# Five of every sixteen quaternion score tiles written to a second PSUM bank

## The chip, the cores and the metric

The kernel runs on one core of a Trainium2 chip. The metric is the device time of one execution in microseconds (us), as the median of several runs; lower is better.

## What is computed

The input x is 4 sequences (batches) of 512 tokens with 128 features. Four sublayers follow one another, each in the form x = x + layernorm(sublayer):

```python
x = x + _layernorm(_L0_attn_ref(_layernorm(x), ...))   # causal attention, 16 heads of 8, relative keys
x = x + _layernorm(_L0_ffn_ref(_layernorm(x), ...))    # gated feed-forward, hidden 384
x = x + _layernorm(_L1_attn_ref(_layernorm(x), ...))   # quaternion attention, 16 heads of 8, no mask
x = x + _layernorm(_L1_ffn_ref(_layernorm(x), ...))    # 8 experts, the 2 best of each token
```

The quaternion attention is the part that the change touches:

```python
scores = jnp.einsum('bthd,bshd->bhts', q_, k_) * scale
...
attn = jax.nn.softmax(scores, axis=-1)
out = jnp.einsum('bhts,bshd->bthd', attn, v_).reshape(B, T, D)
```

## The kernel before

**Rounds and slots.** The program works in six rounds of 64 slots, written out by `plan`. In round r the causal attention of batch r (stage A), the feed-forward of batch r - 1 (stage F) and the quaternion attention of batch r - 2 (stage Q) run side by side. Each engine has one generator for each stage and takes one step of it at each mention in the plan. So the order of the instructions on every engine is fixed: within a slot TensorE takes the Q step ahead of the A step, while ScalarE and VectorE take the A step ahead of the Q step; F, N (the norm and the router behind the quaternion attention) and the rest come last in the slot. Rounds 2 and 3 are the **mixed rounds**, with a causal and a quaternion attention at once. Round 2 runs the quaternion attention of batch 0 from 222 to 360 us of the span, round 3 that of batch 1 from 360 to 490 us. In rounds 4 and 5 (490 to 720 us) no causal attention is left.

**A quaternion score tile.** A batch has 64 of them, one in each slot, numbered i = 0 to 63 here. For tile i, TensorE (line 1821) makes one 128x512 matmul of 128 keys against 512 queries of one head into a PSUM bank, then ScalarE (line 975, "late<-ps") turns it into exponentials, 0.60 us each. In slots with i % 4 = 1 a group of value matmuls follows the score on TensorE (line 1836). In the mixed rounds `quat_banks` gives one bank, QS_BANK = 6, so TensorE waits at each tile for the exponentials of the tile before it. In rounds 4 and 5 it gives two banks, 6 and 0.

**The causal attention beside it.** It has 32 steps n for a batch, one in two slots. In slot 2n TensorE transposes the probabilities of step n (line 1680, in `transpose_probs`); in slot 2n + 1 ScalarE copies these transposes out of PSUM (line 815, in `copy_pT`) and makes the exponentials of step n + 1 (line 901), and TensorE makes the scores of step n + 2 (lines 1655 to 1665, in `scores`), which wait for that copy. VectorE takes the row maxima (line 1257) behind each score group, ahead of its steps of the feed-forward.

**The bank of the causal value sums.** AM = 4 takes the causal value sums (line 1693, `weigh_values`) of 128 queries every 16 slots, in the first slot of the sixteen. VectorE copies them out, TensorE turns them back into the same bank two slots on (line 1700), VectorE divides, TensorE transposes the result into it again four slots on (line 1710), and ScalarE copies that out in slot 5 (`copy_attnT`, semaphore `attnT_ready`). From there to the next sixteen slots the bank holds nothing.

Of the kernel before, what the change touches and what calls it, by code (L numbers as in the profile page):

```python
# [16 lines left out]
def build_sandwich(nc, X, Wq, bq, Wk, bk, Wv, bv, Wo, bo, rel_key, w_gate, w_up, w_down,  # L17
# [4 lines left out]
    ACT = mybir.ActivationFunctionType  # L22
    AXX = mybir.AxisListType.X

    B, S, E = X.shape
    P = 128
# [8 lines left out]
    SPT = P // QS  # L35
# [21 lines left out]
    SLOTS = 2 * GH  # L57
# [4 lines left out]
    AM, QV, QS_BANK, B7 = 4, 5, 6, 7  # L62
# [13 lines left out]
    def plan(quat_first=False):  # L76
# [4 lines left out]
        def put(r, first, stage, b, n, every=1):  # L81
            if 0 <= b < B:
                for k in range(n):
                    other[r * SL + first + k * every].append((stage, b))

        for r in range(B + 2):
# [3 lines left out]
            if a < B:  # L90
                put(r, 2, "R", a, 1)
                put(r, 14, "R", a, 1)
                put(r, 30, "R", a, 1)
            put(r, 0, "A", a - 1, 6)
# [14 lines left out]
            if a + 1 < B:  # L109
                put(r, 41, "H", a + 1, 2, 2)  # L110
                put(r, 47, "H", a + 1, 10)
                put(r, 52, "R", a + 1, 1)
            for slot in (54, 57, 60, SL - 1):
# [64 lines left out]
    def take(stages, quat_first=False):  # L178

        begun = {}  # L180
        for stage, b in plan(quat_first):
            if stage in stages:
                if (stage, b) not in begun:
                    begun[stage, b] = stages[stage](b)
                next(begun[stage, b], None)

    ctx = ExitStack()
    with ctx:
# [5 lines left out]
        def sem(name):  # L194
            return ctx.enter_context(nc.semaphore(name))
# [76 lines left out]
        head_probs = late[:, 0:SLOTS * S].rearrange("p (a s) -> p a s", a=SLOTS)  # L272
# [19 lines left out]
        with ExitStack() as shared:  # L292
            k_parts = shared.enter_context(nc.sbuf_tensor("k_parts", [P, HG, S], f32r))
            q_heads = shared.enter_context(nc.sbuf_tensor("q_heads", [P, 2, GH, S], f32r))
# [60 lines left out]
        ps = ctx.enter_context(nc.psum_tensor("ps", [P, 8, 512], f32))  # L355
# [47 lines left out]
        attnT_ready = Signal(sem("attnT_ready"), T)  # L403
# [10 lines left out]
        e2_ready = Signal(sem("e2_ready"), NCH)  # L414
# [40 lines left out]
        MATS = [qW, kW, vW, oW]  # L455
        QBIAS = [qb, kb, vb, ob]

        def quat_banks(b):
            return [QS_BANK] if b + 2 < B else [QS_BANK, 0]

        def down_bank(e, half):

# [5 lines left out]
        def _(sp):  # L468
# [148 lines left out]
            def all_experts(b):  # L617
                for _ in range(4 * NE + 1):
# [3 lines left out]

            take({"H": head, "R": relative, "W": weights, "S": spread, "Q": quat, "X": by_expert, "C": sums,
                  "D": all_experts})
# [3 lines left out]
        def _(pool):  # L628
# [149 lines left out]

            take({"R": relative, "A": attention, "W": weights, "N": norm, "X": by_expert, "C": sums})

# [32 lines left out]
        def _(act):  # L813
# [153 lines left out]
                yield  # L967

            def quat(b):
                banks = quat_banks(b)  # L970
                for i in range(NCH):
                    act.wait_ge(s2_ready.sem, s2_ready.at(b, i + 1))
                    if b * NCH + i >= SLOTS:
                        act.wait_ge(av2_ps.sem, av2_ps.at(b, i // GH - 1))
                    nc.scalar.activation(head_probs[:, i % SLOTS, :], ps[:, banks[i % len(banks)], :], ACT.Exp  # L975
                                         ).then_inc(e2_ready.sem, 1)
                    yield

# [49 lines left out]
            def all_experts(b):  # L1028
# [16 lines left out]
                for e in range(1, NE):  # L1045
                    for half in range(2):
                        gelus(e, half)
                        yield
                        yield

            take({"I": distances, "H": head, "W": weights, "A": attention, "F": ffn, "Q": quat, "N": norm, "X": by_expert,
                  "D": all_experts})

# [469 lines left out]
        def _(pe):  # L1523
            mm = nc.tensor.matmul
# [159 lines left out]
            def weigh_values(b, t):  # L1684
                pe.wait_ge(pT_first.sem, pT_first.at(b, (t + 1) * SPT))
                pe.wait_ge(pT_second.sem, pT_second.at(b, (t + 1) * SPT))
                if b * T + t:
                    pe.wait_ge(attnT_ready.sem, attnT_ready.at(b, t))
                for k in range(HG):
                    for c in range(t + 1):  # L1690
                        for g in range(GH):
                            h = k * GH + g
                            last = mm(ps[32 * g:32 * g + D + 1, AM, k * P:(k + 1) * P],  # L1693
                                      v_two[:, b % 2, c, h, :], probsT[:, h // HO, c, h % HO::HO, :],
                                      start=(c == 0), stop=(c == t))
                last.then_inc(av_ps.sem, 1)

            def turn_out(bank, src):
                for k in range(4):
                    last = nc.tensor.transpose(ps[:, bank, k * P:(k + 1) * P], src[:, k * P:(k + 1) * P], ident[:])  # L1700
                return last

            def attention(b):
# [15 lines left out]
                for n in range(NST):  # L1719
                    t = n // SPT - 1  # L1720
                    if t >= 0 and n % SPT == 0:
                        weigh_values(b, t)
                    transpose_probs(b, n)
                    if t >= 0:
                        if n % SPT == 1:
                            turn_tile(t)
                        if n % SPT == 2:
                            attn_T(t)
                    yield
                    if n + 2 < NST:  # L1730
                        scores(b, n + 2)
                    yield
                weigh_values(b, T - 1)
                yield
                yield
# [66 lines left out]
                yield  # L1802

            def quat(b):
                banks = quat_banks(b)
                R = len(banks)
                pe.wait_ge(b7_free, fill_no["F", b, 35] + 1)
                if b >= 1:
                    pe.wait_ge(e2_ready.sem, e2_ready.at(b, 0))
                if R > 1:  # L1810
                    pe.wait_ge(pT_first.sem, pT_first.at(B, 0))
                    pe.wait_ge(pT_second.sem, pT_second.at(B, 0))
                for i in range(NCH + 5):
                    hg, kc, g = i // (KC * GH), i // GH % KC, i % GH
                    if i < NCH:
                        if i % (KC * GH) == 0:
                            pe.wait_ge(k_spread[hg].sem, k_spread[hg].at(b + 1, 0))
                            pe.wait_ge(q_spread[hg].sem, q_spread[hg].at(b + 1, 0))
                        if i >= R:
                            pe.wait_ge(e2_ready.sem, e2_ready.at(b, i - R + 1))  # L1820
                        mm(ps[:, banks[i % R], :], k_parts[:, hg, kc * P:(kc + 1) * P], q_heads[:, hg % 2, g, :],  # L1821
                           start=True, stop=True).then_inc(s2_ready.sem, 1)
                    if 5 <= i < NCH + 5 and i % GH == 1:
                        values(b, (i - 5) // GH)
                    if i >= 19 and (i - 19) % (KC * GH) == 0:
                        pe.wait_ge(outT2_ready.sem, outT2_ready.at(b, (i - 19) // (KC * GH) + 1))
                        turn_out(QV, outT2).then_inc(turned2_ps.sem, 1)
                    yield

            def values(b, j):  # L1830
                hg, kc = j // KC, j % KC
                pe.wait_ge(e2_ready.sem, e2_ready.at(b, GH * (j + 1)))
                if kc == 0 and b + hg:
                    pe.wait_ge(attn2_ready.sem, attn2_ready.at(b, hg))
                for g in range(GH):
                    last = mm(ps[32 * g:32 * g + D + 1, QV, :], v2_two[:, b % 2, kc, hg * GH + g, :],  # L1836
                              head_probs[:, (GH * j + g) % SLOTS, :], start=(kc == 0), stop=(kc == KC - 1))
                last.then_inc(av2_ps.sem, 1)
# [75 lines left out]
            def all_experts(b):  # L1914
# [40 lines left out]
                for e in range(NE):  # L1955
                    for half in range(2):
# [4 lines left out]
                        yield  # L1961

            take({"H": head, "W": weights, "A": attention, "F": ffn, "Q": quat, "N": norm,
                  "X": by_expert, "D": all_experts},
                 quat_first=True)
# [26 lines left out]
```

## Time and profile before

| | |
|---|---|
| time, median of 3 runs (lowest, highest) | 828.93 us (826.94, 829.10) |
| the profiled execution: its time, its span | 829.26 us, 827.1 us |
| mean granted clock of TensorE | 0.958 of full speed |
| busy share of the span: TensorE matmul, VectorE, ScalarE, GpSimd | 86%, 50%, 59%, 22% |

The span runs from the first to the last instruction of the program; 2.2 us of the time lie outside it. All positions below are microseconds from the start of the span. An engine is busy while an instruction of it runs; the ends of matmuls are modelled, so that a matmul that follows another without a pause starts a little before the recorded end of the one before it.

### The profile page before, as it was taken

Reading aid. Unit: us, or ns where it says so; the run is one execution under the profiler, and the core shown is the slowest. Engines: PE = TensorE matmul, PEld = TensorE weight load, DVE = VectorE, ACT = ScalarE, POOL = GpSimd, SP = SyncE. Lnnn points to the kernel's source line nnn. Section 1 sums busy time; section 2 is a strip of 40 time slices with the busy share of each in tenths; the row PEclk is TensorE's granted clock in tenths of the full one; section 3 lists DMA queues with packets and bytes.
Section 4 is the critical chain, followed back from the end, with each engine's and each line's share of the span. In section 5 each row is a group of like instructions: output and inputs, shape, how many; then the busy total and the mean of one; then the engine's idle time right before and its main releaser. Section 6 shows DMA issues by size and latency. Waiting matters only on the chain. (4 is left out here: it accounts for less than half of the span.)

```text
span 827.1 us, 20028 instructions
## 1 busy us (share of the span) xinstructions
PE 714.4 (86%) x7633; PEld 491.1 (59%) x7633; DVE 415.5 (50%) x1391; ACT 487.8 (59%) x1075; POOL 178.9 (22%) x307
## 2 busy tenths in 40 slices
PE   5779998999889999888999986888896879689996
PEld 3557775666645656655566653465662657367875
DVE  3344626484254384225355566474775655561147
ACT  3465575476667587766858754548653556455531
POOL 7100120000100000010100005033316287044430
PEclk9998999999899999999999999989997999989998
DMA  4610310000600100421000322000331021111110
GB/s 118 213 15 5 158 8 6 5 2 15 182 6 17 17 2 1 135 67 17 3 17 2 108 73 75 20 20 23 122 97 52 23 74 47 29 36 36 36 45 26
DMA packets 72354, 40.36 MB, mean 49 GB/s; under 512 B 42726, under 2 KB 62140, under 8 KB 72132
## 3 DMA queue, kind: packets, MB, share of 16 engines
q1 hardware_dynamic: 70468, 35.81, 15.6%
q0 software_dynamic: 1536, 3.15, 1.3%
q8 instruction: 61, 1.00, 0.5%
q14 instruction: 33, 0.27, 0.1%
q10 hardware_dynamic: 256, 0.13, 0.1%
HBM read 20.98 MB, written 17.96 MB: 47 GB/s over the span
## 5 line engine op out<-in xcount | busy, mean ns | idle before, releaser
L975 ACT ACTIVATE late<-ps 128x512 f32<-128x512 f32 x256 | 150.8, 604 | 133.7 <-PE ps L1821 132.0
L1257 DVE TENSOR_REDUCE neg_max<-ps 128x2 f32<-128x32 f32 (+31 forms) x128 | 90.3, 706 | 158.3 <-PE ps L1665 153.3
L1821 PE MATMUL ps<-q_heads,k_parts 128*128 128x512 f32 x256 | 131.1, 530 | 15.5 <-ACT late L975 12.6
L815 ACT ACTIVATE probsT<-ps 128x128 f32<-128x128 f32 (+3 forms) x271 | 103.1, 429 | 68.2 <-PE ps L1680 48.3
L901 ACT ACTIVATE probs<-ps,neg_max 128x16 f32<-128x16 f32 (+31 forms) x256 | 110.3, 493 | 15.9 <-DVE neg_max L1257 15.3
L1680 PE MATMUL ps<-ident,probs 128*128 128x128 f32 x640 | 97.5, 283 | 11.0 <-ACT probs L901 10.7
L679 POOL TENSOR_TENSOR q_wide<-qT,eighth_mask 128x1024 f32<-128x1024 f32 x16 | 31.3, 1956 | 285.2 <-PE ps L1665 159.5
L1680 PEld LDWEIGHTS ps<-ident,probs 128*128 128x128 f32 x640 | 75.9, 143 | 28.3 <-ACT probs L901 15.8
L1821 PEld LDWEIGHTS ps<-q_heads,k_parts 128*128 128x128 f32 x256 | 47.9, 195 | 66.2 <-ACT late L975 42.8
L1836 PE MATMUL ps<-late,v_two 128*9 128x512 f32 x512 | 70.8, 627 | 9.6 <-DVE late L1243 7.9
L1658 PE MATMUL ps<-kT_two,q_wide 64*64 64x262 f32 (+16 forms) x1024 | 74.3, 356 | 4.2 <-DMA q_rel<-q_by_token 2.3
L1661 PE MATMUL ps<-toep,q_rel 64*64 64x262 f32 (+16 forms) x1024 | 71.4, 341 | 0.0
L752 POOL COPY probsT<-w1T 128x512 f32 x45 | 28.8, 641 | 136.1 <-DVE probsT L1445 74.9
L1909 PE MATMUL ps<-probsT 128*128 128x128 f32 x360 | 50.3, 285 | 1.1 <-DVE probsT L1445 1.1
L1897 PEld LDWEIGHTS ps<-probsT 128*128 128x128 f32 x360 | 49.2, 202 | 3.0 <-issue 1.4
L1658 PEld LDWEIGHTS ps<-kT_two,q_wide 64*64 64x64 f32 x1024 | 32.7, 140 | 30.4 <-issue 22.8
L1897 PE MATMUL ps<-probsT 128*128 128x128 f32 x360 | 50.2, 285 | 0.0
L1909 PEld LDWEIGHTS ps<-probsT 128*128 128x128 f32 x360 | 46.4, 201 | 3.3 <-issue 3.2
L725 POOL DMA_INDIRECT x_by_expert<-xn,row_no x24 | 23.4, 974 | 107.7 <-DVE row_no L1408 101.6
L1661 PEld LDWEIGHTS ps<-toep,q_rel 64*64 64x64 f32 x1024 | 41.2, 141 | 8.6 <-issue 1.0
L1693 PE MATMUL ps<-probsT,v_two 128*9 128x128 f32 x1280 | 41.1, 286 | 0.3 <-issue 0.3
L1035 ACT ACTIVATE late<-ps,b1T 128x512 f32<-128x512 f32 x32 | 22.0, 688 | 29.7 <-PE ps L1920 29.7
(274 smaller groups left out, 1144.9 us busy)
## 6 DMA issues: line engine op xcount, KB each, us to landing
k_parts<-k_half SPq DMA_DIRECT2D x16, 256.0 KB, 3.1
q_parts<-q_half SPq DMA_DIRECT2D x16, 256.0 KB, 3.8
k_parts<-k_parts SPq DMA_DIRECT2D x16, 256.0 KB, 3.0
q_heads<-q_parts SPq DMA_DIRECT2D x64, 64.0 KB, 1.9
x_by_expert<-q_heads SPq DMA_DIRECT2D x3, 960.0 KB, 5.8
probsT<-x_by_expert SPq DMA_DIRECT2D x45, 64.0 KB, 1.8
y_by_expert<-probsT SPq DMA_DIRECT2D x45, 64.0 KB, 1.5
q_rel<-q_by_token SPq DMA_DIRECT2D x128, 8.0 KB, 2.4
```

Source lines behind the costliest of these rows:

```text
L815: return nc.scalar.activation(o, i, ACT.Copy)
L901: nc.scalar.activation(probs[:, k, 0:L], ps[:, k, 0:L], ACT.Exp, bias=neg_max[:, n % 4, o:o + 1]).then_inc(exp_ready.sem, 1)
L975: nc.scalar.activation(head_probs[:, i % SLOTS, :], ps[:, banks[i % len(banks)], :], ACT.Exp).then_inc(e2_ready.sem, 1)
L1257: nc.vector.tensor_reduce(neg_max[:, n % 4, :], ps[:, k:k + OCT, 0:QS * (n + 1)], axis=AXX, op=ALU.max, negate=True).then_inc(max_ready.se ...
L1658: mm(bank[:, nears[z]:ends[z]], q_wide[rows, t % 2, blocks[z], :, :], kT[rows, nears[z]:ends[z]], start=(not nears[z]), stop=False, skip_g ...
L1661: mm(bank[:, nears[z]:ends[z]], q_rel[rows, t % 2, blocks[z], :, :], toep[rows, S - ends[z] + nears[z]:S], start=False, stop=False, skip_g ...
L1680: last = nc.tensor.transpose(ps[:, turned_bank(b, n, o), c * P:(c + 1) * P], probs[:, k, c * P:(c + 1) * P], ident[:])
L1693: last = mm(ps[32 * g:32 * g + D + 1, AM, k * P:(k + 1) * P], v_two[:, b % 2, c, h, :], probsT[:, h // HO, c, h % HO::HO, :], start=(c == ...
L1821: mm(ps[:, banks[i % R], :], k_parts[:, hg, kc * P:(kc + 1) * P], q_heads[:, hg % 2, g, :], start=True, stop=True).then_inc(s2_ready.sem, 1)
L1836: last = mm(ps[32 * g:32 * g + D + 1, QV, :], v2_two[:, b % 2, kc, hg * GH + g, :], head_probs[:, (GH * j + g) % SLOTS, :], start=(kc == 0 ...
L1897: last = mm(ps[:, 1 + m % 2, k * P:(k + 1) * P], wc[:, m % 4, k * P:(k + 1) * P], xgT[:, m % 2, :], start=(b == BY_GELU), stop=True, skip_ ...
L1909: last = mm(ps[:, AM, 0:P], hb[:, n % 3, m * P:(m + 1) * P], wc[:, (b * NT + n) % 4, W1 + m * P:W1 + (m + 1) * P], start=(m == 0), stop=(m ...
```

## The change

Tiles i % 16 = 6, 8, 10, 12 and 14 of the mixed rounds go to bank AM, the eleven others stay in bank 6. Each tile now waits for the exponentials of the last tile in its own bank, which `bank_before` finds: that is tile i - 2 for i % 16 = 7 to 15, tile i - 1 for i % 16 = 0 to 5, and for i % 16 = 6 no tile nearby. Tile i % 16 = 6, the first in AM, also waits until ScalarE has copied the causal result out of it. `weigh_values` of the mixed rounds waits for the exponentials of tile i % 16 = 14. ScalarE reads each tile from its bank. Rounds 4 and 5 keep their two banks and their order; no instruction but waits is added, and no engine's order changes.

```diff
-        def quat_banks(b):
-            return [QS_BANK] if b + 2 < B else [QS_BANK, 0]
+        AM_IDLE = range(6, 2 * SPT, 2)
+
+        def in_am(b, i):
+
+            return b + 2 < B and i % (2 * SPT) in AM_IDLE
+
+        def quat_bank(b, i):
+            if b + 2 < B:
+                return AM if in_am(b, i) else QS_BANK
+            return (QS_BANK, 0)[i % 2]
+
+        def bank_before(b, i):
+
+            return next((k for k in range(i - 1, -1, -1) if quat_bank(b, k) == quat_bank(b, i)), -1)
...
-                    nc.scalar.activation(head_probs[:, i % SLOTS, :], ps[:, banks[i % len(banks)], :], ACT.Exp
+                    nc.scalar.activation(head_probs[:, i % SLOTS, :], ps[:, quat_bank(b, i), :], ACT.Exp
...
                 if b * T + t:
                     pe.wait_ge(attnT_ready.sem, attnT_ready.at(b, t))
+                if b >= 2:
+                    pe.wait_ge(e2_ready.sem, e2_ready.at(b - 2, 2 * SPT * (t + 1) - 1))
...
-                        if i >= R:
-                            pe.wait_ge(e2_ready.sem, e2_ready.at(b, i - R + 1))
-                        mm(ps[:, banks[i % R], :], k_parts[:, hg, kc * P:(kc + 1) * P], q_heads[:, hg % 2, g, :],
+                        if bank_before(b, i) >= 0:
+                            pe.wait_ge(e2_ready.sem, e2_ready.at(b, bank_before(b, i) + 1))
+                        if in_am(b, i) and not in_am(b, i - 2):
+                            pe.wait_ge(attnT_ready.sem, attnT_ready.at(b + 2, i // (2 * SPT)))
+                        mm(ps[:, quat_bank(b, i), :], k_parts[:, hg, kc * P:(kc + 1) * P], q_heads[:, hg % 2, g, :],
                            start=True, stop=True).then_inc(s2_ready.sem, 1)
```

## Rows read from the trace of the kernel before

**Rows 1.** Page, part 1 (busy us, share, instructions), part 5 (busy, mean ns | idle before).

```profile
PE 714.4 (86%) x7633; PEld 491.1 (59%) x7633; DVE 415.5 (50%) x1391; ACT 487.8 (59%) x1075; POOL 178.9 (22%) x307
...
L1680 PE MATMUL ps<-ident,probs 128*128 128x128 f32 x640 | 97.5, 283 | 11.0 <-ACT probs L901 10.7
```

**Rows 2.** Stages: stretch, length, busy us (instructions) by engine, granted clock, DMA share, GB/s.

```profile
238.00:252.00 14.00, 11.02 (x156) 5.92 (x158) 11.27 (x51) 9.01 (x28) 1.96 (x1) 1.00 0.12 16
...
372.00:388.00 16.00, 13.89 (x160) 7.72 (x150) 8.66 (x47) 10.18 (x31) 1.95 (x1) 0.89 0.07 5
```

**Rows 3.** TensorE's waits from 222 to 490 us: total us, times, longest us.

```profile
PE ps L1821 <- ACT late L975: 8.4, 20, 1.1
PE ps L1655 <- ACT probsT L815: 5.2, 8, 1.7
```

**Rows 4.** Timeline of round 2, tiles 9 to 15: start, us, engine, line; in brackets idle before.

```profile
240.70 1.05 PE L1836 MATMUL ps<-late,v_two 128*9 128x512 f32 x8
...
242.09 0.21 PE L1665 MATMUL ps<-ahead_mask,ahead_pick 64*64 64x16 bf16 x4
...
242.23 0.50 PE L1821 MATMUL ps<-q_heads,k_parts 128*128 128x512 f32 x1
...
242.43 0.39 DVE L1257 TENSOR_REDUCE neg_max<-ps 128x2 f32<-128x224 f32 x1 [0.81 <-PE ps L1665]
...
243.42 0.50 PE L1821 MATMUL ps<-q_heads,k_parts 128*128 128x512 f32 x1 [0.47 <-ACT late L975]
...
243.85 0.21 PEld L1658 LDWEIGHTS ps<-kT_two,q_wide 64*64 64x64 f32 x8 [0.24 <-ACT probsT L815]
...
244.74 0.50 PE L1821 MATMUL ps<-q_heads,k_parts 128*128 128x512 f32 x1 [0.21 <-ACT late L975]
...
245.92 0.50 PE L1821 MATMUL ps<-q_heads,k_parts 128*128 128x512 f32 x1 [0.47 <-ACT late L975]
...
249.34 0.45 DVE L1257 TENSOR_REDUCE neg_max<-ps 128x2 f32<-128x288 f32 x1
...
249.83 0.65 ACT L901 ACTIVATE probs<-ps,neg_max 128x144 f32<-128x144 f32 x2 [0.36 <-DVE neg_max L1257]
```

**Rows 5.** Timeline of round 3, tiles 6 to 14.

```profile
371.22 0.31 ACT L815 ACTIVATE attnT<-ps 128x128 f32<-128x128 f32 x1
...
372.04 0.51 PE L1821 MATMUL ps<-q_heads,k_parts 128*128 128x512 f32 x1
...
374.49 0.50 PE L1821 MATMUL ps<-q_heads,k_parts 128*128 128x512 f32 x1 [0.26 <-ACT late L975]
...
380.56 0.51 PE L1821 MATMUL ps<-q_heads,k_parts 128*128 128x512 f32 x1 [0.20 <-ACT late L975]
...
381.76 0.69 PE L1821 MATMUL ps<-q_heads,k_parts 128*128 128x512 f32 x1 [0.47 <-ACT late L975]
...
382.37 1.90 PE L1836 MATMUL ps<-late,v_two 128*9 128x512 f32 x8
```

**Rows 6.** Timeline of the last slots of round 2 (tile 62).

```profile
354.78 1.05 PE L1836 MATMUL ps<-late,v_two 128*9 128x512 f32 x8
...
356.29 0.63 ACT L975 ACTIVATE late<-ps 128x512 f32<-128x512 f32 x1
356.97 0.51 PE L1821 MATMUL ps<-q_heads,k_parts 128*128 128x512 f32 x1 [1.14 <-ACT late L975]
...
357.51 0.60 ACT L975 ACTIVATE late<-ps 128x512 f32<-128x512 f32 x1 [0.59 <-PE ps L1821]
```

**Rows 7.** Timeline of the last slots of round 3 (tile 62).

```profile
487.47 0.51 PE L1821 MATMUL ps<-q_heads,k_parts 128*128 128x512 f32 x1 [0.64 <-ACT late L975]
...
488.01 0.60 ACT L975 ACTIVATE late<-ps 128x512 f32<-128x512 f32 x1 [0.59 <-PE ps L1821]
```

**Rows 8.** Timeline of TensorE in the middle of round 3 (before tile 41).

```profile
436.64 0.82 PE L1680 MATMUL ps<-ident,probs 128*128 128x128 f32 x6
437.49 0.50 PE L1821 MATMUL ps<-q_heads,k_parts 128*128 128x512 f32 x1
```

More of the change, by code:

```diff
@@ L969, in quat @@
             def quat(b):
-                banks = quat_banks(b)
                 for i in range(NCH):
@@ L1804, in quat @@
             def quat(b):
-                banks = quat_banks(b)
-                R = len(banks)
                 pe.wait_ge(b7_free, fill_no["F", b, 35] + 1)
@@ L1809, in quat @@
                     pe.wait_ge(e2_ready.sem, e2_ready.at(b, 0))
-                if R > 1:
+                if b + 2 >= B:
                     pe.wait_ge(pT_first.sem, pT_first.at(B, 0))
```

## The prediction

> **What bounds the kernel now.** I read the page first: TensorE has a matmul in flight 86% of the span, no other engine more than 59% [rows 1]. So the time is TensorE's work plus the pauses that others force on it, and the question is how long it waits for ScalarE's exponentials in the mixed rounds. The view of waits gives the answer in total: from 222 to 490 us TensorE stood idle ahead of a quaternion score 8.4 us, 20 times, until "ACT late" let it go [rows 3]. That is all there is to win by this route, and part of it lies in tiles that the change leaves alone. Second in that list are the causal scores, which wait 5.2 us for ScalarE's copy of the transposes; the change doesn't touch this wait, but time freed just ahead of it lands in it.
>
> Then the stages. The pauses sit in the first 16 slots of each mixed round, where the causal rows are short and TensorE has little else: 11.02 us busy of 14 in round 2, 13.89 of 16 in round 3 [rows 2]. VectorE is busy 11.27 of 14 in round 2 there, 8.66 of 16 in round 3 [rows 2]; that will matter.
>
> Last the timeline, for the price of one wait. An exponential that ends at 356.92 (356.29 + 0.63) lets the next score begin at 356.97, and its own exponential begins at 357.51 [rows 6]. So the loop over one bank is 0.05 + 0.54 + 0.60 = 1.19 us for a tile, and ScalarE is idle for 0.59 of it unless it has other work. Two banks take the 0.05 + 0.54 out where TensorE could have issued the score earlier, and only there.
>
> **The change part by part.**
>
> *Idle before a score counts too little.* A score that nothing holds begins before the modelled end of its predecessor: the one at 242.23 is 0.07 ahead of 242.30 (242.09 + 0.21) [rows 4]. Behind transposes the overlap is larger, an estimate: one is recorded with 0.28 us [rows 1], six in a row with 0.82 [rows 8], so they start (0.82 - 0.28) / 5 = 0.11 apart, and what follows the last one may start 0.28 - 0.11 = 0.17 before its recorded end. So a wait behind causal scores costs its idle time plus 0.07, one behind transposes its idle time plus 0.17.
>
> *Round 2, tiles 8 to 15.* Even tiles follow the causal scores, odd ones the transposes. Held are tiles 8 and 12 (about 0.2 us idle each; 0.21 for tile 12) and 9, 11, 13 and 15 (0.47 each); 10 and 14 are not [rows 4]. Behind tiles 9 and 13 come value matmuls and then scores, all TensorE work in a row, so the whole 0.47 + 0.17 is won, twice: 1.28. Behind 11 and 15 come causal scores that wait for ScalarE's copy (the weight load at 243.85 [rows 4]); their 0.47 moves into that wait and wins nothing. Tiles 8 and 12: 2 x (0.2 + 0.07) = 0.54. TensorE could win 1.8. But VectorE is next: it has one pause of 0.81 us, ahead of the maxima at 242.43, then no pause until the maxima at 249.34, and for these ScalarE's exponentials wait at 249.83 [rows 4]. So the stretch can shrink by VectorE's pause and no more: **0.8 us**. Below it I allow 0.4 (if only one odd tile's gain arrives), above it 1.1.
>
> *Round 3, tiles 8 to 15.* The same pattern, with tile 9 not held because the projection of the feed-forward stands ahead of it. Tiles 8 and 12 give 0.26 + 0.07 and 0.20 + 0.07, tile 13 gives 0.47 + 0.17 and has the values behind it [rows 5]: 0.33 + 0.27 + 0.64 = **1.2 us**. VectorE has slack here [rows 2]. Bounds 0.6 and 1.4.
>
> *The last slots of each round.* At tile 62 the causal attention has no further scores, so TensorE waits 1.14 us in round 2 and 0.64 in round 3 for the exponentials of tile 61 [rows 6, 7]. With tile 62 in AM the score is there when ScalarE ends tile 61, and ScalarE goes on at 356.92 in place of 357.51. The last causal copy, tile 63, the first scores and the exponentials of the next round follow on ScalarE one behind another. So ScalarE's idle 0.59 is the price, not TensorE's 1.14: 2 x 0.59 = **1.2 us** [rows 6, 7]. Bounds 0.6 (one of them hidden by the next round's start) and 1.2.
>
> *The three later sixteens of each round.* The causal rows are long, and TensorE reaches the even tiles about when the bank is free. Tile 41 of round 3 is the dearest: it begins at 437.49, behind the transposes' modelled end at 437.46 (436.64 + 0.82) [rows 8], where 0.2 earlier is possible, and it has values behind it. Eleven other tiles, of i % 16 = 8, 9, 10, 12, 13 and 14, begin right behind the exponential and would begin about 0.05 earlier (the release above): 0.55; one more gives 0.1. Odd tiles without values, only lengthen the wait for the copy. Together **0.9 us**, bounds 0 and 1.5.
>
> *The new waits.* At i % 16 = 6 TensorE waits for the copy of the causal result. Queued behind it are the transposes, the next score and all else of TensorE, so it would be costly if it held. At the start of round 3 that copy ends at 371.53 (371.22 + 0.31) and tile 6 begins at 372.04 [rows 5]: 0.5 us of cover; later in the round the copy stands ahead of tile 5's exponentials on ScalarE, for which the kernel now waits at that place. If the cover went, each would cost up to the 0.31 us of the copy. The wait in `weigh_values` is for an exponential two tiles back, which TensorE's own score in that slot already waited beyond. Cost of both: nothing; there is no row of a wait that is already met, so I bound the 16 of them by 0 and 16 x 0.05 = 0.8 us (the release above). No wait becomes a later one than before, no DMA moves past another, and SyncE's and GpSimd's queues are as they were.
>
> **The sum.** 0.8 + 1.2 + 1.2 + 0.9 = 4.1 us, half of the 8.4 that the view of waits allows. Against the profiled execution's 829.3 us that is 825.2; its time lies 0.3 above the median, so 824.9 from the median. I say **825.0**.
>
> What speaks for the route in general: the trace shows the loop over one bank and the pauses. The Trainium skill (Perfetto Trace Analysis, Matmuls) has the rule that independent matmul groups should rotate through different PSUM banks, so that the evacuation of one lies beside the matmuls of the next. Taken alone, it would free all 8.4 us and give 820.9; the rows of VectorE's full stretch and of the copy waits are why I don't go there.
>
> **The rivals.**
>
> *The waits only change their names (within 0.3%).* TensorE arrives earlier and waits for the causal copies, for VectorE's maxima or for the feed-forward's bank instead. For it: the 5.2 us before causal scores, the odd tiles 11 and 15, and VectorE without pause in round 2 [rows 3, 4]. Against it: in tiles 9 and 13 TensorE has 2 us of its own work behind the pause. If only ScalarE's own pauses at the round ends come off, the gain is 1.2, 828.1 us. The page TensorE: Matmul & The Clock Gate of the Trainium skill (HAM oscillation) reports a kernel in which PSUM double-buffering "gave no further gain"; by it the time would be that of this rival or none at all, 828 to 829. Chance 0.25, with 0.03 more for a change that does nothing at all because its effect stops at tile 16, where one bank is used again: 829.
>
> *The clock stays up (faster still).* In round 3 the stretch 372 to 388 was granted 0.89 of full clock [rows 2]: 0.11 x 16 = 1.8 us of full-speed work, about 3.5 us at 1.2 GHz. The fall came right behind these pauses; the value group at 382.37 took 1.90 us where the one at 240.70 took 1.05 [rows 4, 5]. If TensorE, now busier before it, keeps 2.4 GHz, another 0.9 (that group alone) to 1.8 us come off: 825.0 - 1.3 = 823.7. Chance 0.15.
>
> *The clock falls more often (slower).* Place: the light first sixteens and rounds 4 and 5, where TensorE works in bursts. Each fall like the one at 382 costs 0.9 to 1.8 us. It decides from five additional falls on: 825.0 + 5 x 1.3 = 831.5, over the 831.4 where slower begins. The Trainium skill (TensorE: Matmul & The Clock Gate, A second HAM failure mode: psum-queue depth-cycling) tells of a kernel whose clock oscillated while it cycled through PSUM banks; here the change removes small pauses and adds none, so I give it little. Chance 0.05.
>
> **How the numbers follow.** The forecast (gain 2.5 to 5.5 us) has 0.52, clock up 0.15, names changed or nothing 0.28, clock down 0.05. A measurement of this kernel can tell about 0.3%, 2.5 us, from no change; faster is below 826.4, slower above 831.4. That makes faster 0.67, same 0.28, slower 0.05. The terms' lower ends sum to 0.4 + 0.6 + 0.6 + 0 - 0.8 = 0.8 us and the upper to 1.1 + 1.4 + 1.2 + 1.5 = 5.2. The range leaves out the last of each: 822.8 (upper ends with the clock up: 829.3 - 5.2 - 1.3) to 828.2 (ScalarE's round ends alone).
>
> **What would show it.** TensorE's idle time ahead of line 1821 until "ACT late" falls from 8.4 us to 3 or 4 between the same slots, all of it in tiles 0 to 7 of each sixteen; in tiles 9 and 13 it is gone. ScalarE begins tile 62 right behind tile 61, with no 0.59 ahead. The maxima of step 8 in round 2 still follow VectorE's own work without pause. Idle ahead of line 1655 and 1658 until "ACT probsT" grows by 1 to 2 us. Round 2 gets shorter by about 1.7 us (0.8 + 0.6 + 0.3), round 3 by about 2.4, rounds 4 and 5 by nothing. The forecast is wrong if the two rounds shrink by less than 2.5 together, or if the time after 490 us grows by what they gave.

## The result and the profile after

The changed kernel takes 822.2 us in the median of 12 runs (821.4 to 825.5), the kernel before 828.0 in as many beside it (824.3 to 834.1). The ratio is 0.9938, with a 95% interval of 0.9921 to 0.9956: faster by 0.6%, where 825.0 against 828.9, 0.5%, was forecast. Timed once more on another occasion (below), the ratio was 0.9964 (0.9940 to 0.9989), so the size of the gain in the times is known only roughly, 3 to 6 us. The profiled execution took 821.6 us, with a span of 819.4.

TensorE's waits in the same slots, rounds 2 and 3 (in the changed kernel 222 to 484 us); to be read against [rows 3], with line 1834 for 1821, 986 for 975, 827 for 815 and 1666 and 1669 for 1655 and 1658:

```profile
PE ps L1666 <- ACT probsT L827: 6.3, 9, 1.8
PE ps L1669 <- ACT probsT L827: 4.7, 10, 0.7
PE ps L1834 <- ACT late L986: 3.3, 6, 1.7
```

The wait for the exponentials fell from 8.4 to 3.3 us. The longest that is left, 1.73 us, stands ahead of tile 16 of round 2, where the kernel before waited 0.71:

```profile
251.12 0.47 PE L1821 MATMUL ps<-q_heads,k_parts 128*128 128x512 f32 x1 [0.71 <-ACT late L975]
```

The causal scores wait 11.0 us for the copy of the transposes, 4.5 more than before (5.2 and 1.3). So much of the idle time changed its name, and the question is how much was won.

The timeline of round 2, tiles 11 to 16, against [rows 4]:

```profile
241.63 0.39 DVE L1268 TENSOR_REDUCE neg_max<-ps 128x2 f32<-128x224 f32 x1
241.69 0.48 PE L1834 MATMUL ps<-q_heads,k_parts 128*128 128x512 f32 x1
...
242.83 0.45 PE L1669 MATMUL ps<-kT_two,q_wide 64*64 64x120 f32 x8 [0.66 <-ACT probsT L827]
...
243.69 1.96 POOL L691 TENSOR_TENSOR q_wide<-qT,eighth_mask 128x1024 f32<-128x1024 f32 x1 [20.33 <-PE ps L1676]
...
243.91 0.48 PE L1834 MATMUL ps<-q_heads,k_parts 128*128 128x512 f32 x1
...
244.81 0.86 DVE L1127 TENSOR_SCALAR root<-moments 128x4 f32<-128x4 f32 x1
...
248.33 0.85 DVE L1268 TENSOR_REDUCE neg_max<-ps 128x2 f32<-128x288 f32 x2
...
248.81 0.65 ACT L913 ACTIVATE probs<-ps,neg_max 128x144 f32<-128x144 f32 x2 [1.38 <-DVE neg_max L1268]
...
250.09 0.47 PE L1834 MATMUL ps<-q_heads,k_parts 128*128 128x512 f32 x1 [1.73 <-ACT late L986]
```

Tiles 11 and 13 begin with no pause ahead of them (0.47 each before). Behind tile 11 the scores now stand 0.66 us for the copy: its gain went there. Tile 13 begins 2.0 us earlier than before (243.91 for 245.92), but the maxima only 1.0 earlier (248.33 for 249.34), with VectorE busy without a pause since 239. TensorE gives the other microsecond back ahead of tile 16, where its wait grew by 1.02.

The end of round 2, against [rows 6]:

```profile
354.51 0.51 PE L1834 MATMUL ps<-q_heads,k_parts 128*128 128x512 f32 x1
...
355.12 1.11 ACT L986 ACTIVATE late<-ps 128x512 f32<-128x512 f32 x2
```

Tile 62 lies ready 0.6 us before ScalarE comes to it, and the exponentials of tiles 61 and 62 take 1.11 us as a pair, where before one took 0.63, then came 0.59 of pause, then the other.

The stages of the first sixteen of each round, against [rows 2] (columns as there):

```profile
238.00:251.00 13.00, 9.95 (x156) 5.86 (x158) 10.97 (x51) 9.11 (x27) 1.96 (x1) 1.00 0.14 19
369.60:383.10 13.50, 11.61 (x162) 7.31 (x150) 8.39 (x45) 10.04 (x31) 1.96 (x1) 1.00 0.05 4
```

Round 2 does its work in 13 us in place of 14, VectorE 84% busy. In round 3 the clock was granted in full, where the kernel before had 0.89 in the profiled execution.

**Where the time went.** The order on each engine is fixed, so the same exponentials can be compared across kernels. The table gives the time from the start of one tile's exponentials to another's, from one traced execution of each kernel (us). The kernels of the other columns are those of the experiments below:

| stretch | before | changed | waits_only | first16 | only62 | middle | odd |
|---|---|---|---|---|---|---|---|
| round 2, tile 4 to 17 | 20.27 | 19.27 | 20.25 | 19.93 | 20.27 | 20.24 | 18.87 |
| round 2, tile 17 to 61 | 102.21 | 102.06 | 102.17 | 103.15 | 102.22 | 102.04 | 102.04 |
| round 2, tile 61 to 63 | 2.67 | 1.91 | 2.67 | 2.67 | 1.91 | 2.66 | 1.91 |
| round 3, tile 0 to 4 | 9.35 | 8.84 | 9.02 | 9.59 | 8.83 | 10.07 | 9.06 |
| round 3, tile 4 to 17 | 21.46 | 18.89 | 19.88 | 18.90 | 19.91 | 19.88 | 18.61 |
| round 3, tile 17 to 61 | 95.79 | 95.39 | 95.76 | 95.81 | 95.81 | 95.36 | 95.28 |
| round 3, tile 61 to 63 | 2.68 | 1.91 | 2.68 | 2.68 | 1.91 | 2.68 | 1.91 |
| round 4, tile 0 to tile 0 of round 5 | 123.80 | 122.11 | 122.11 | 122.07 | 123.02 | 124.59 | 123.62 |

Of the 7.7 us by which the two profiled spans differ, 1.00 + 0.15 + 0.76 come from round 2, 0.40 + 0.77 from round 3 outside its first sixteen, and 1.0 of the 2.57 from that first sixteen (19.88 to 19.91 is what it takes in the three kernels of the table with the old pauses and the clock up). That is 4.1 us (4.08). The passages from tile 63 to the next tile 0 give 0.05 back each, so 4.0. The other 3.7 are not in the terms of the banks: 1.6 us for the clock near 382, 0.5 in tiles 0 to 4 of round 3, where the value sums broke off for a moment in some executions and not in others, and 1.7 in round 4, whose order the change doesn't touch (round 5 gave 0.1 back). Round 4 alone took 122.11 us in this execution of the changed kernel and 124.57 in the other one that was traced (changed_again).

### The profile page after: what moved, and what is told of

The parts are those of the page before. It is cut to its first block and busy times, and to the rows that moved or that the text cites. A ratio compares the mean times of both kernels' runs of the same rounds, so it can differ in the third digit from the quotient of the medians.

```text
span 819.4 us, 20042 instructions
## 1 busy us (share of the span) xinstructions
PE 705.7 (86%) x7633; PEld 488.6 (60%) x7633; DVE 414.9 (51%) x1391; ACT 487.5 (59%) x1075; POOL 178.5 (22%) x307
```

## The experiments

The first four take the change apart.

**The waits alone (waits_only).**

```diff
             if b + 2 < B:
-                return AM if in_am(b, i) else QS_BANK
+                return QS_BANK
```

> All score tiles of the mixed rounds stay in bank 6, but the new waits of the change are there (four for the causal copy and four ahead of the value sums in each of the two rounds). Theory (the waits are met before TensorE reaches them): the time of the kernel before, within 0.5 us. Rival (each wait costs an issue of its own, my upper bound of 0.05 us each): 0.8 us slower.

Measured: 826.4 us (824.5 to 829.7), ratio 0.9981 (0.9962 to 0.9999). Not slower, and by the table no stretch of the mixed rounds is longer than before: 20.25 for 20.27, 102.17 for 102.21. The 16 waits cost nothing that a stretch shows, and the rival with 0.8 us falls. The median is 1.7 us lower than that of the kernel before, more than the 0.5 I expected, though no such gain stands in the stretches between tiles 4 and 63. The mean granted clock of these runs was 0.962, of the kernel before beside them 0.960. A ratio of 0.998 is therefore no proof of a gain here.

**The first sixteen of each round (first16).**

```diff
-            return b + 2 < B and i % (2 * SPT) in AM_IDLE
+            return b + 2 < B and i % (2 * SPT) in AM_IDLE and i < 2 * SPT
```

> Bank 4 is used in the first sixteen tiles of each mixed round alone. Theory from the two traces: 1.0 us less in each round, 2.0 us in all, and on top of it what the clock gives where it no longer falls near 382 us of the span (1.6 us in the traced execution). Rival (my terms as forecast): 0.8 and 1.2 us. Rival (waits only change their names): nothing, and the odd tiles' pause reappears ahead of tile 16.

Measured: 827.9 us (823.7 to 834.2), ratio 1.0002 (0.9975 to 1.0029). The time shows no gain, the trace does. Round 3 needs 18.90 us from tile 4 to 17, just as in the changed kernel. Round 2 needs 16.81 us from tile 4 to 16, the same as the changed kernel, where the kernel before needs 17.81. Right behind tile 16 the clock fell in this execution, which adds 0.66 us up to tile 17 (19.93 for 19.27) and 0.9 behind it:

```profile
238.00:258.00 20.00, 16.94 (x220) 10.40 (x219) 12.78 (x54) 13.08 (x39) 1.96 (x1) 0.91 0.12 19
```

The granted clock is 0.91 of full over these 20 us. Round 5 took 2 us longer than elsewhere as well (103.6 for 101.6). The mean granted clock of its 12 runs was 0.957, of the kernel before beside it 0.960. So the theory's 1.0 holds in both rounds, the time alone couldn't have told, and whether the change itself brings such falls is taken up below.

**Tile 62 of each round (only62).**

```diff
-            return b + 2 < B and i % (2 * SPT) in AM_IDLE
+            return b + 2 < B and i == NCH - 2
```

> Bank 4 is used for tile 62 of each mixed round alone. Theory: ScalarE goes from tile 61 to tile 62 without its pause of 0.59 us, and in the overlapped way in which it goes on when the next input lies ready, 0.12 more: 0.71 to 0.77 us in each round, 1.5 us in all. Forecast's term: 1.2 us. Rival (the next round's start hides it): 0.8 or less. The clock near 382 us should still fall, since the pauses in the first sixteen tiles of round 3 are there.

Measured: 825.9 us (824.4 to 829.1), ratio 0.9979 (0.9960 to 0.9998), 1.7 us less, which is no more than the waits alone showed, so the time proves nothing here. The table has 1.91 for 2.67 and 2.68 at both round ends: 1.53 together, as the theory said and more than the forecast's 1.2. It decides against the rival. One part of the expectation failed: the clock did not fall in the first sixteen of round 3, although the old pauses stand there. Nor did it with the waits alone, whose row for the stretch that had 0.89 in the kernel before is

```profile
372.00:388.00 16.00, 13.87 (x194) 8.38 (x184) 9.94 (x51) 10.72 (x32) 1.96 (x1) 1.00 0.10 13
```

**Tiles 16 to 61 (middle).**

```diff
-            return b + 2 < B and i % (2 * SPT) in AM_IDLE
+            return b + 2 < B and i % (2 * SPT) in AM_IDLE and 2 * SPT <= i < NCH - 2
```

> Bank 4 is used for tiles 16 to 61 of each mixed round, not for the first sixteen nor for tile 62. Theory from the two traces: 0.14 us in round 2 and 0.40 in round 3, 0.5 us in all. Forecast's term: 0.9 us. Rival (long causal rows hide all of it): nothing.

Measured: 828.5 us (825.1 to 829.8), ratio 0.9999 (0.9980 to 1.0018): nothing that the time can tell. In the table 0.17 and 0.43 us are won between tiles 17 and 61, 0.6 together.

So the parts add up: 1.0 + 1.0, 1.5 and 0.6 make 4.1, and the 0.1 lost between the rounds leaves 4.0. Each part's stretch is within 0.03 us of its stretch in the whole where the clock is level.

**VectorE's chain shortened, in the kernel before (cut_before) and in the changed one (cut_after).** The same edit in both:

```diff
-                step(nc.vector.tensor_tensor(out=z, in0=z, in1=v, op=ALU.mult))
-                step(nc.vector.scalar_tensor_tensor(out=z, in0=z, scalar=-1.25 / c, in1=z,
-                                                    op0=ALU.add, op1=ALU.mult))
+                if not short:
+                    step(nc.vector.tensor_tensor(out=z, in0=z, in1=v, op=ALU.mult))
+                    step(nc.vector.scalar_tensor_tensor(out=z, in0=z, scalar=-1.25 / c, in1=z,
+                                                        op0=ALU.add, op1=ALU.mult))
...
-                root_of(moments, rstd[:])
+                root_of(moments, rstd[:], short=(no == turn_no["F", 1, 5]))
```

and two more of the steps likewise.

> The kernel before, with four of the nine small VectorE steps (0.20 us each, 0.8 us in all) left out of the second square root of the feed-forward in round 2 (the result of that root is cruder for it). They lie between the maxima of steps 7 and 8 of the causal attention. Theory (VectorE sets the pace of the first sixteen of round 2 only once the change has freed TensorE): the stretch from tile 4 to tile 17 shrinks from 20.27 us by 0.36, the pause that ScalarE has there for VectorE's maxima. Rival (VectorE doesn't bound there at all): nothing.

> The changed kernel with the same four VectorE steps left out in round 2. Theory: the stretch from tile 4 to tile 17 shrinks from 19.27 us by nearly all of the 0.8 us, as VectorE is without a pause there and TensorE stands 1.73 us ahead of tile 16. Rival (ScalarE or the clock holds it): 0.4 or less. Round 3, where nothing is left out, keeps its 18.89 us between the same tiles.

One execution of each was taken (826.2 and 821.8 us), so only the stretches count. Measured from tile 4 to 17 of round 2: before 20.27 to 19.80, 0.47 less; changed 19.27 to 18.48, 0.79 less, all of the four steps. The wait ahead of tile 16 shrank with it:

```profile
248.62 0.65 ACT L913 ACTIVATE probs<-ps,neg_max 128x144 f32<-128x144 f32 x2 [0.59 <-DVE neg_max L1270]
...
249.91 0.47 PE L1836 MATMUL ps<-q_heads,k_parts 128*128 128x512 f32 x1 [0.95 <-ACT late L986]
```

0.95 in place of 1.73 us, and ScalarE waits 0.59 for the maxima in place of 1.38. Round 3 has 18.89 as before. In the changed kernel all of the 0.8 us taken from VectorE comes off the stretch, so VectorE sets its pace; in the kernel before only the first 0.47 did (0.36 expected). This is the cap that the forecast named.

**The odd tiles in bank 4 (odd).** The changed kernel leaves tile 16 in the bank of tile 15, which is the last of its sixteen.

```diff
-        AM_IDLE = range(6, 2 * SPT, 2)
+        AM_IDLE = range(7, 2 * SPT, 2)
...
-                    pe.wait_ge(e2_ready.sem, e2_ready.at(b - 2, 2 * SPT * (t + 1) - 1))
+                    pe.wait_ge(e2_ready.sem, e2_ready.at(b - 2, 2 * SPT * (t + 1)))
```

> The odd tiles 7, 9, 11, 13, 15 of each sixteen go to bank 4 in place of 6, 8, 10, 12, 14; the value sums then wait for the exponentials of tile 15. Tile 16, in bank 6, no longer waits for those of tile 15, for which TensorE stands 1.73 us in round 2 and 0.24 in round 3. Theory: the score of tile 16 and its exponentials move ahead of that wait: 0.4 to 0.5 us less in each first sixteen, 0.1 later, about 1 us in all against the changed kernel. Rival (the value sums wait for tile 15 just the same and take back all of it): nothing.

Measured: 823.3 us (822.9 to 825.6), ratio 0.9941 (0.9917 to 0.9964). The table shows 18.87 for 19.27 and 18.61 for 18.89: 0.40 and 0.28 less (0.4 to 0.5 each expected), and 0.11 in the later tiles of round 3. Tile 16 goes ahead of the wait, and the value sums stand in its place:

```profile
249.62 0.50 PE L1834 MATMUL ps<-q_heads,k_parts 128*128 128x512 f32 x1
...
250.68 1.08 ACT L986 ACTIVATE late<-ps 128x512 f32<-128x512 f32 x2
251.43 1.06 PE L1706 MATMUL ps<-probsT,v_two 128*9 128x128 f32 x32 [1.30 <-ACT late L986]
```

ScalarE makes the exponentials of tiles 15 and 16 as a pair. The rival falls in the trace, and the gain of 0.8 us lies under what the times tell.

**Tile 0 freed as well (odd_free).**

```diff
-                    pe.wait_ge(e2_ready.sem, e2_ready.at(b, 0))
+                    pe.wait_ge(e2_ready.sem, e2_ready.at(b, 0 if b == LAST else -1))
```

> As the kernel with the odd tiles, and in rounds 3 and 4 tile 0 waits for the exponentials of tile 62 of the batch before in place of tile 63, which lies in the other bank now. TensorE stands 1.3 us ahead of tile 0 of round 4 in the changed kernel. Theory: 0.4 us less at the start of round 4 and up to 0.3 at that of round 3, beyond the gain of the odd tiles. Rival: the value sums behind tile 0 wait for tile 63 and take it back.

Measured: 822.8 us (819.1 to 829.5), ratio 0.9942 (0.9917 to 0.9967). From tile 63 to tile 0 it took 1.23 us into round 3 and 1.06 into round 4, where the kernel with the odd tiles has 1.28 and 1.29: 0.05 and 0.23, together 0.28 of the 0.7 that I expected. What holds the rest is not shown; the rival, that all of it is taken back, is not borne out either at the start of round 4.

**The changed kernel and the odd tiles once more (changed_again, odd_again).**

> The changed kernel as it is, timed once more against the kernel before. Theory (4.0 us from the mixed rounds, the rest from runs that met fewer falls of the clock): a ratio near 0.995, and at equal granted clock 4.0 to 4.6 us less. Rival (the change itself keeps the clock up): at least 5 us less again, with a mean granted clock above that of the kernel before by 0.002 or more.

> The kernel with the odd tiles in bank 4, timed on the same chip as the changed kernel. Theory: 0.8 us less than the changed kernel (0.40 and 0.28 in the first sixteens, 0.1 later), which lies under what the times can tell. Rival (the clock falls more often in it): equal or slower.

Measured: the changed kernel 824.4 us (820.5 to 828.6), ratio 0.9964 (0.9940 to 0.9989), 3.0 us less; mean granted clock 0.956 for its 12 runs, 0.960 for the 17 of the kernel before beside them. The odd tiles 823.0 (820.2 to 824.2), ratio 0.9933 (0.9907 to 0.9958). The rival that the change keeps the clock up falls. In this profiled execution of the changed kernel the clock fell just behind the first sixteen of round 2, as in first16: from 236 to 256 us it was granted 0.91 of full. Tile 16 begins at 248.51 behind a wait of 1.73 us; TensorE was busy 2.27 of the 4 us up to 250 at full clock, and the next 4 us were granted 0.57.

Over all runs of the kernels here, the time moves by 4.6 us for each 0.01 of mean granted clock (a line through 163 runs, with one slope). Brought to the same clock by it, the changed kernel lies 4.6 us under the kernel before (24 and 70 runs, give or take 0.5 as a 95% interval; the others in brackets likewise), the one with tile 62 alone 1.3 (0.6), the one with the first sixteen 1.3 (0.9), the one with the waits alone 0.1 (0.8). The odd tiles lie 0.2 under the changed kernel (0.7): unclear as a time.

## Why the prediction was right, and where not

**What bounds the kernel.** Of 8.4 us of waits I let half be won, and 4.0 came off, by the routes that I named. One reading was wrong in size. The waits for the copies grew by 4.5 us, not by "1 to 2". The idle times also can't be added up to the gain: 5.1 us vanished ahead of the quaternion scores and 4.5 appeared ahead of the causal ones, which leaves 0.6. The idle time recorded before a score misses the part of the pause that lies under the modelled end of the matmul before it. I had put that part at 0.17 us behind transposes. It was 0.24: tiles 9 and 13 of round 2 had 0.47 of idle time each and moved 0.71 against the tile before them.

**Round 2, first sixteen: 0.8 forecast, 1.0 measured.** The mechanism was right: TensorE was freed of 2.0 us (I had 1.8, short by the two times 0.07 above), and VectorE's full stretch took half of it back; shortening that stretch by 0.8 gave 0.79. The term was 0.2 short because, beside its pause of 0.81, VectorE had one long step in it that could shrink: at 245.61 a small TENSOR_SCALAR of the square root took 1.08 us in the kernel before, 0.86 at 244.81 after it. It ends with GpSimd's work both times (see the end).

**Round 3, first sixteen: 1.2 forecast, 1.0 measured.** Here one step of mine failed. I counted 0.33 us for tile 8. TensorE did reach it earlier (371.78 in place of 374.49, 0.33 more than tiles 2 to 6 moved), but behind it stands the projection at the head of the feed-forward's stage. It writes bank 7, and waits until ScalarE has copied the quaternion attention's result of batch 0 out of that bank (to 372.54):

```profile
371.90 0.64 ACT L827 ACTIVATE late<-ps 128x512 f32<-128x512 f32 x1
...
372.59 0.19 PEld L1553 LDWEIGHTS ps<-bias_hl,bias_pick 128*128 128x128 f32 x1 [0.33 <-ACT late L827]
```

At tile 9 the gain was zero again. I had taken the projection as TensorE's own work. Tiles 12 and 13 gave 0.28 and 0.72 (0.27 and 0.64 forecast).

**The round ends: 1.2 forecast, 1.5 measured.** Right place, size off by 0.17 each: I took ScalarE's idle 0.59 for the price of the pause, but two exponentials whose inputs lie ready also overlap by 0.12, which a pause between them prevents (1.11 us for the pair, against 0.63 + 0.60). The last 0.05 of each came between tiles 62 and 63; its cause is not shown.

**The later sixteens: 0.9 forecast, 0.55 measured.** Tile 41 of round 3 was right: the exponentials of tile 42 come 0.30 us earlier against those of tile 41 (0.2 forecast). The small ones were overcounted. Of the eleven times 0.05, five show (tiles 40, 58 and 60 of round 2, 40 and 44 of round 3). The others win nothing. Where the next causal scores wait for the copy anyway, an earlier tile, even or odd, only lengthens that wait.

**The new waits: 0 forecast, 0 measured**, within the bound of 0.8.

**The two rounds** were to shrink by 1.7 and 2.4 us; without the clock's part they did by 1.9 and 2.2.

**The sum** of 4.1 stands against 4.0 in the traces. That it came out so near is in part luck, because the terms' misses cancel: +0.2, -0.2, +0.3, -0.4, and 0.1 lost between the rounds. The forecast time, 825.0, lies above the medians of both series (822.2 and 824.4). In the first series the kernel before ran 0.9 us faster than the median that the forecast started from, and the changed kernel's lead was 5.8 us rather than 4.0. As a bare time 822.2 lies 0.6 under the lower end of the range, 822.8; as a ratio, 0.9938 lies inside (822.8 to 828.2 against 828.9 is 0.9926 to 0.9991). The rivals' times and that lower end were taken from the profiled 829.3 us, the forecast from the median 828.9, an inconsistency of 0.3 to 0.4 us.

**The rivals.** That the waits only change their names was half true, for 4.5 us of idle time, and false for the time. "The clock stays up" described the first profiled execution and was the wrong reading: the pauses in round 3 did not bring the fall near 382 us by themselves, since four kernels with these pauses (waits_only, only62, middle, cut_before) took 19.9 us there, with no fall. "The clock falls more often" had little chance from me because "the change removes small pauses and adds none". That premise was false: ahead of tile 16 of round 2 the wait grew from 0.71 to 1.73 us, and behind tile 11 a wait of 0.66 arose. Three traces have the 1.73 (two of the changed kernel and that of first16), and in two of them the clock fell near 250 us, 1.5 to 1.6 us after tile 16 began (changed_again and first16). The four other traces with the first sixteen changed have 0.95 or 1.30 us of wait there and no fall, the five without the change none either. These are too few executions to tell chance from cause, and it stays open. A fall costs 1.6 us (20.08 + 92.36 against 19.27 + 91.54 from tile 4 to 17 and from 17 to 56), as I had it with 0.9 to 1.8. The cause of the 0.6 us between the traces' 4.0 and the 4.6 of the times at equal clock is open too; it is about as large as their uncertainty.

The traces agree with the rule on rotating PSUM banks (the Trainium skill, Perfetto Trace Analysis, Matmuls): in the second bank the score of tile 62 lies ready at 355.02 us, before ScalarE begins the exponentials of tile 61 at 355.12. The 8.4 us that I had set beside the rule were not to be had, and half of them came off, since VectorE and the copies were next. The sentence on PSUM double-buffering that "gave no further gain" in another kernel (the Trainium skill, TensorE: Matmul & The Clock Gate, HAM oscillation) does not hold for this one: 4.0 us came off in the traces, 1.5 of them with tile 62 alone.

## What to carry to other kernels

Price a second buffer by what comes next on the path: behind each wait that it removes, look whether the following instruction is the same engine's own work (the pause is won) or waits for a third engine (it only moves), and take the idle time of the next engine in the stretch as the cap. Put the tile that must wait at the end of a group into the bank that the first tile of the next group doesn't need. Look at the new longest wait as well, and at the clock behind it. When single times scatter by more than the gain, compare the same instructions across traces: stretches between fixed instructions repeated to about 0.03 us here, while the times of one kernel spread over 8 us and more.

## What the runs showed of the hardware beyond expectation

**VectorE held by GpSimd.** The step at 244.81 above, a TENSOR_SCALAR of 128x4 elements from SBUF to SBUF, took 0.86 us and ended at 245.67; GpSimd's product of 128x1024 ended at 245.65. In the kernel before the same step ran from 245.61 to 246.69. All twelve traces show the step beside this product in round 2: 1.07 or 1.08 us in the five without the first sixteen changed, 0.86 or 0.87 in the seven with it, and each time it ends 0.02 to 0.03 us after GpSimd does. The same step of an earlier feed-forward is held in the same way while GpSimd clears a tile (81.87 + 3.51 = 85.38, and 83.94 + 1.47 = 85.41 in the changed kernel). While GpSimd only sends off an indirect DMA (789.28 to 790.22 us), the step takes 0.17 at 789.35. In round 3 of the changed kernel, where GpSimd is idle, it takes 0.16:

```profile
81.87 3.51 POOL L712 MEMSET q_heads<- 128x4096 f32 x1 [24.49 <-DVE w2T L1080]
...
83.94 1.47 DVE L1127 TENSOR_SCALAR root<-moments 128x4 f32<-128x4 f32 x1
...
381.35 0.16 DVE L1127 TENSOR_SCALAR root<-moments 128x4 f32<-128x4 f32 x1
```

Other VectorE instructions ran beside GpSimd at their usual length, the maxima of 0.42 us at 244.47 among them. That GpSimd's work holds the step is inferred from these ends, which follow those of GpSimd's product and of its clearing; no run took GpSimd's work away. The Trainium skill (GPSIMD Engine Reference, Specifications) says that GpSimd's SBUF interfaces are shared with VectorE, with contention for VectorE instructions in a 2-port mode or with two SBUF inputs. The ends agree with contention. The step reads a single tensor, so of the two cases only the first could be it, and no row here shows which mode the step ran in.

**The clock's share of the scatter.** The granted clock of a whole execution went from 0.944 to 0.968 over the runs of this study, with the same program and the same data as well, and by the line above 0.01 of it goes with 4.6 us. For the kernel before, whose 70 runs went from 823.6 to 834.3 us with a clock from 0.950 to 0.968, the clock accounts for about 60% of the variance of the time.
